# The next sequence's rows are combined behind the head pairs; late norms, bias and quantisation of X are rearranged

## What was changed

It is one diff with these parts:

- The next sequence's residual rows are fetched into XT and its 32 gathers issued by GpSimd during head pairs 5 and 6, instead of during the feed-forward tiles. DVE combines all rows and takes their statistics after its last row maximum, ahead of the projection.
- DVE refines the reciprocal roots of these rows after tile 2. ACT writes the normalised rows (ZN) after tiles 3 and 4 and the residual rows (XN, in the upper half of V) after tiles 5 and 6. GpSimd copies XN to X once the output has left X.
- ACT turns the normalised rows of the next sequence (`turned`) before the late layer norm, not after it.
- The projection's bias leaves PE: DVE computes 2X + bias ahead of the projection, and the residual addition takes that. The projection goes through the tiles in order.
- The statistics of both late layer norms are taken tile by tile behind the residual additions; only the aggregation stays at the end.
- X is quantised in four groups of two tiles, all ahead of the first product of the feed-forward layer. PE turns the tiles of X one by one, and ACT evacuates them along the way.

```diff
-        Xin = Vf[:, 2 * S:4 * S].rearrange("p (t d) -> p t d", t=TT)
+        XN = Vf[:, 2 * S:4 * S].rearrange("p (t d) -> p t d", t=TT)
+        Xin = XT[:, :, :].rearrange("p c s -> p (c s)").rearrange("p (t d) -> p t d", t=TT)
         Y1, Y2 = (v.rearrange("p (t d) -> p t d", t=TT) for v in (Qhf, Khf))
-        R, ZN = Xin, Y2
+        R, ZN = Y1, Y2
...
+            def fetch(b):
+
                 F["xin"].inc(pool.dma_start(
                     Xin, x_mid.rearrange("(n p) d -> p n d", p=P)[:, bass.ds(b * TT, TT), :]), by=16)
                 F["cp"].inc(pool.tensor_copy(posb[:, :, :], posy[:, bass.ds(b, 1), :, :].rearrange("p o k t -> p (o k) t")))
-                F["cp"].wait(pool, b, 1)
-                hold(pool, "pool")
                 F["svc"].inc(pool.tensor_copy(svb[:, :, :], sv[:, bass.ds(b, 1), :, :].rearrange("p o k t -> p (o k) t")))
-                for g in range(TT // 2):
+            def gathers(groups):
+
+                for g in groups:
                     for t in (2 * g, 2 * g + 1):
                         for k, dst in enumerate((Y1, Y2)):
                             F[f"gat{g}"].inc(pool.indirect_dma_start(
                                 dst[:, t, :], None, y_slot[:, :], bass.IndirectOffsetOnAxis(posb[:, k, t:t + 1], 0)), by=16)
-                F["xn"].wait(pool, b, TT)
+            def sequence(b, more):
+                F["xfree"].wait(pool, b, 1)
+                F["xw"].wait(pool, b, TT)
+                hold(pool, "pool")
+                F["xn"].inc(pool.tensor_copy(X[:, :, :], XN))
+                F["xn"].wait(pool, b, 1)
                 hold(pool, "pool")
                 F["vm"].inc(pool.memset(V[:, :, :, DH:32], 1.0))
...
                                 MR[at:at + TT, p % 2, :].bitcast(F32)), by=16)
+                    if more and p == 5:
+                        F["vv"].wait(pool, b, TT)
+                        F[f"stk{NB - 1}"].wait(pool, b, NP // NB * STK)
+                        hold(pool, "pool")
+                        fetch(b + 1)
+                        F["cp"].wait(pool, b, 1, 1)
+                        hold(pool, "pool")
+                        gathers((0, 1))
+                    if more and p == 6:
+                        gathers((2, 3))
...
+            def next_residual(rows):
+
+                for t in rows:
+                    F["xw"].inc(act.activation(XN[:, t, :], R[:, t, :], ACT.Identity, scale=rstd[:, 0, t:t + 1], bias=nmr[:, 0, t:t + 1]))
+
+            def turned(b, ahead):
+                for u in range(4):
+                    c, th = u // 2, u % 2
+                    F["trp"].wait(act, b, u + 1, ahead)
+                    F["xt"].inc(act.activation(XT[:, c, th * HALF:(th + 1) * HALF], PS[:, u, :], ACT.Identity,
+                                               scale=lnw[:, c:c + 1], bias=lnb[:, c:c + 1]))
...
                             evac_o(p - 1)
                 evac_o(NP - 1)
+                if more:
...
+                        ins = act.activation(XT[:, :, t * P:(t + 1) * P],
+                                             PS[:, 4 + k, t % 2 * D:(t % 2 + 1) * D].rearrange("p (c n) -> p c n", c=DC), ACT.Copy)
+                    F["xt"].inc(ins)
+                    if k == 0:
+                        act.preload_act_table_set("silu_and_others")
...
                     F["sg"].inc(act.activation(SGb.rearrange("p (a n) -> p a n", a=2), PS[:, 0:2, 0:IH], ACT.Silu))
                 silu(0)
-                turned_half(1)
                 for t in range(TT):
                     if t + 1 < TT:
                         silu(t + 1)
                     else:
                         act.preload_act_table_set("natural_log_exp_and_others")
...
+                                                   PS[:, 5, D:2 * D].rearrange("p (c n) -> p c n", c=DC), ACT.Copy))
                     if t:
                         F["dp"].wait(act, b, t)
                     act.activation(HT[:, 0:4, :], PS[:, 4, :].rearrange("p (c n) -> p c n", c=4), ACT.Copy)
                     act.activation(HT[:, 4, :], PS[:, 5, 0:P], ACT.Copy)
                     F["htv"].inc(act.activation(HT[0:I - 5 * P, 5, :], PS[0:I - 5 * P, 5, P:2 * P], ACT.Copy))
+                    if more and t in (3, 4):
+                        next_rows(b, 1, halves[t - 3])
+                    if more and t in (5, 6):
+                        next_residual(halves[t - 5])
                 if more:
-                    ahead_norm(b, 1)
+                    turned(b, 1)
                 late_norm(1)
...
                     o = PS[:, 6 + n % 2, 0:D]
                     for c in range(DC):
-                        pe.matmul(o, MT[:, c, t * P:(t + 1) * P], wproj[:, c, :], start=(c == 0), stop=False)
-                    F["pr"].inc(pe.matmul(o, ones_row[:, :], bproj_sb[:, :], start=False, stop=True))
+                        ins = pe.matmul(o, MT[:, c, n * P:(n + 1) * P], wproj[:, c, :], start=(c == 0), stop=(c == DC - 1))
+                    F["pr"].inc(ins)
...
-                    F["xq"].wait(pe, b, th + 1)
+                def x_tile_turn(t, bank, at):
+
+                    F["xq"].wait(pe, b, t // 2 + 1)
                     for c in range(DC):
-                        for q in range(4):
-                            ins = pe.transpose(PS[:, 4 * th + c, q * P:(q + 1) * P], XQv[:, 4 * th + q, c * P:(c + 1) * P], ident[:, :])
-                        F["trp"].inc(ins)
+                        ins = pe.transpose(PS[:, bank, at + c * P:at + (c + 1) * P], XQv[:, t, c * P:(c + 1) * P], ident[:, :])
+                    return ins
...
+                F["trp"].inc(x_tile_turn(1, 4, D))
                 gate_up(0)
-                turn_half(1)
-                F["xt"].wait(pe, b, 8)
+                F["trp"].inc(x_tile_turn(2, 5, 0))
                 for t in range(TT):
                     if t + 1 < TT:
                         gate_up(t + 1)
                     if t:
                         down(t - 1)
                     F["hq"].wait(pe, b, t + 1)
+                    if t == 0:
+                        F["xt"].wait(pe, b, 4 + 2)
+                    elif t + 2 < TT:
+                        F["xl"].wait(pe, b, t)
                     for c in range(IC):
                         k = min(P, I - c * P)
                         ins = pe.transpose(PS[0:k, 4 + c // 4, (c % 4) * P:(c % 4 + 1) * P], HQ[:, c * P:c * P + k], ident[:, :])
+                    if t + 3 < TT:
+                        ins = x_tile_turn(t + 3, 5, D)
                     F["htp"].inc(ins)
                 down(TT - 1)
...
...
-                def layer_norm(i, src):
-
-                    for rows in halves:
-                        row_statistics(src, rows, link)
-                    F["vel"].inc(dve.tensor_scalar(vl[:, :], mv[:, :, 1], LN_EPS, None, ALU.add))
+                def late_statistics(flow, t):
+
+                    F[flow].wait(dve, b, t + 1)
+                    hold(dve, "dve")
+                    return dve.bn_stats(stl[:, t, :], R2[:, t, :])
+
+                def late_norm(i, last, own):
+
+                    link(last)
+                    hold(dve, "dve")
+                    for t in range(TT):
+                        ins = dve.bn_aggr(mvl[:, t, :], stl[:, t, :])
+                    link(ins)
+                    F["vel"].inc(dve.tensor_scalar(vl[:, :], mvl[:, :, 1], LN_EPS, None, ALU.add))
...
-                        F["xd"].inc(dve.tensor_scalar(X[:, t, :], src[:, t, :], mv[:, t, 0:1], rl[:, t:t + 1],
+                    F["nml"].inc(dve.scalar_tensor_tensor(nl[:, :], mvl[:, :, 0], -1.0, rl[:, :], ALU.mult, ALU.mult))
+                    for t in range(own):
+                        F["xd"].inc(dve.tensor_scalar(X[:, t, :], R2[:, t, :], mvl[:, t, 0:1], rl[:, t:t + 1],
                                                       ALU.subtract, ALU.mult))
...
+                F["xn"].wait(dve, b, 1)
+                hold(dve, "dve")
+                for t in range(TT):
+                    ins = dve.scalar_tensor_tensor(X[:, t, :], X[:, t, :], 2.0, bproj_sb[:, :], ALU.mult, ALU.add)
+                F["x2"].inc(ins)
+                if more:
+                    for g in range(TT // 2):
+                        combine(b, 1, step, (2 * g, 2 * g + 1))
+                    ahead_variance(step)
+
                 def proj_add(n):
-                    t = tile_of(n)
                     F["pr"].wait(dve, b, n + 1)
                     if n == 0:
-                        F["xn"].wait(dve, b, TT)
-                        hold(dve, "dve")
-                    F["rr"].inc(dve.scalar_tensor_tensor(R2[:, t, :], X[:, t, :], 2.0, PS[:, 6 + n % 2, 0:D],
-                                                         ALU.mult, ALU.add))
+                        F["x2"].wait(dve, b, 1)
+                    F["rr"].inc(dve.tensor_tensor(R2[:, n, :], PS[:, 6 + n % 2, 0:D], X[:, n, :], ALU.add))
...
+                    if n >= 3:
+                        late_statistics("rr", n - 3)
                 proj_add(TT - 2)
```

(114 more changed lines are left out.)

55 lines of the change are left out of this document (24 added, 31 removed).

## What the kernel has to compute

```python
x = _layernorm(x + L0_attn(x, ...))
x = _layernorm(x + L0_ffn(x, Wg, W1, b1, W2, b2))       # top-2 of 8 experts
x = _layernorm(x + L1_attn(x, ...))                     # L1_attn(z) = z + out below
x = _layernorm(x + L1_ffn(x, w_gate, w_up, w_down))

# L1_attn
zn = (z - mu) / jnp.sqrt(var + 1e-05) * ln_w + ln_b
qkv = (zn @ W_qkv + b_qkv)                              # 16 heads of 16
attn = jax.nn.softmax(scores, axis=-1)
out = msa_cat @ W_proj + b_proj
return z + out

# L1_ffn
gate = fp4_linear(x, w_gate)                            # 256 -> 704
y = fp4_linear(x, w_up)
h = jax.nn.silu(gate) * y
return fp4_linear(h, w_down)                            # 704 -> 256; x and h quantised in blocks of 16
```

## Baseline

| engine | busy us | share of the span |
|---|---|---|
| PE (matmuls) | 1646.4 | 85% |
| DVE | 1273.3 | 66% |
| ACT | 821.5 | 42% |
| POOL | 247.0 | 13% |

### Its profile

One profiled execution on the slowest core, in us unless ns is written; L12 is line 12 of the kernel. 1 busy time (PEld: TensorE's weight loads), 2 busy tenths in 40 slices (PEclk: granted clock), 3 DMA queues, 4 the chain that ended last, 5 costly groups with the idle time before them and its releaser, 6 DMA issues.

```text
span 1941.7 us, 25619 instructions
## 1 busy us (share of the span) xinstructions
PE 1646.4 (85%) x7898; PEld 931.7 (48%) x7898; DVE 1273.3 (66%) x2488; ACT 821.5 (42%) x1231; POOL 247.0 (13%) x323
## 2 busy tenths in 40 slices
PE   5879999992999986879999686999985868999696
PEld 2758888881433334534333354433333534333364
DVE  3672322113799829958994687688938958896486
ACT  1302333321377652144777213266762143677321
POOL 0232222203000102100000030000001200100000
PEclk8979999995799998987999798799997987999898
DMA  3128777762322001032210020312000122220000
GB/s 119 65 79 249 248 229 228 228 175 73 64 34 35 2 1 44 23 68 34 38 18 2 1 66 23 66 24 35 12 1 30 36 49 40 35 34 2 1 1 22
DMA packets 86058, 122.93 MB, mean 63 GB/s; under 512 B 16458, under 2 KB 62668, under 8 KB 85916
## 3 DMA queue, kind: packets, MB, share of 16 engines
q1 hardware_dynamic: 73916, 97.79, 19.5%
q0 software_dynamic: 12000, 23.35, 4.3%
HBM read 76.71 MB, written 18.61 MB: 49 GB/s over the span
## 4 chain that ended last, share of the span: by engine, by line
PE 59%; DVE 26%; issue 7%; ACT 4%; DMA 2%; POOL 1%; DVEq 0%; SPq 0%; ACTq 0%; POOLq 0%
PE PS L857 11%; PE PS L900 10%; DVE MX L1331 10%; PE PS L782 7%; PE PS L794 7%; PE PS L835 3%; PE PS L977 3%; PE PS L887 2%; PE PS L987 2%; PE PS L944 1%; ACT Pb L628 1%; PE PS L733 1%; DMA Qs<-MR 1%; DVE qmx L1209 1%; PE PS L843 1%
## 5 line engine op out<-in xcount | busy, mean ns | idle before, releaser
L1331 DVE TENSOR_REDUCE MX<-PS 128x1 f32<-128x512 f32 x1024 | 636.2, 683 | 78.0 <-PE PS L857 77.0
L628 ACT ACTIVATE Pb<-PS 128x1024 f32<-128x1024 f32 x512 | 498.3, 1023 | 201.8 <-PE PS L887 201.0
L857 PE MATMUL PS<-Ks,Qs 48*128 48x512 f32 x1024 | 396.4, 488 | 33.7 <-DVE MX L1331 10.8
L857 PEld LDWEIGHTS PS<-Ks,Qs 48*128 48x128 f32 x1024 | 177.5, 198 | 359.4 <-DVE MX L1331 332.8
L887 PE MATMUL PS<-Qs,Ks 50*128 50x512 f32 x1024 | 309.7, 452 | 13.4 <-DMA Qs<-MR 8.1
L900 PE MATMUL PS<-Pb,V 128*32 128x512 f32 x2048 | 282.7, 625 | 2.7 <-ACT Pb L628 2.7
L887 PEld LDWEIGHTS PS<-Qs,Ks 50*128 50x128 f32 x1024 | 145.4, 193 | 65.7 <-ACT Pb L628 52.6
L1241 DVE TENSOR_TENSOR V<-PS,V 128x512 f32<-128x512 f32 x39 | 27.0, 692 | 204.4 <-PE PS L794 204.3
L492 POOL DMA_DIRECT2D Qs<-MR x128 | 65.8, 521 | 664.2 <-PE PS L887 300.5
L794 PE MATMUL PS<-Pb,OT 128*128 128x256 f32 x624 | 141.0, 380 | 0.0
L557 ACT ACTIVATE OT<-PS,b1t 128x256 f32<-128x256 f32 x156 | 65.4, 470 | 160.2 <-PE PS L782 160.2
(11 more groups left out here) (261 smaller groups left out, 1850.7 us busy)
## 6 DMA issues: line engine op xcount, KB each, us to landing
Pb<-W SPq DMA_DIRECT2D x78, 512.0 KB, 3.9
y_slot<-V SPq DMA_DIRECT2D x39, 256.0 KB, 3.9
Qs<-Qh SPq DMA_DIRECT2D x128, 64.0 KB, 2.3
Ks<-Kh SPq DMA_DIRECT2D x128, 64.0 KB, 2.3
V<-b SPq DMA_DIRECT2D x39, 128.0 KB, 3.6
V<-x_mid POOLq DMA_DIRECT2D x4, 1024.0 KB, 6.3
out<-X SPq DMA_DIRECT2D x4, 1024.0 KB, 4.6
OT<-xT SPq DMA_DIRECT2D x2, 1024.0 KB, 6.2
```

The lines of the kernel that those rows point to most:

```text
L628: F["ex"].inc(act.activation(Pb[:, kt % 2, 2 * qh:2 * qh + 2, :], PS[:, 2 * qh:2 * qh + 2, :], ACT.Exp, scale=0.25))
L857: F["slp"].inc(pe.matmul(PS[:, slot_bank(i), :], Qs[rows, p % NB, t * P:(t + 1) * P], Ks[rows, p % NB, kh * HALF:(kh + 1) * HALF], start=T ...
L1331: F["sld"].inc(dve.tensor_reduce(MX[:, p % 2, a, t, kh:kh + 1], PS[:, slot_bank(i), :], AX.X, ALU.max))
```

## Measured

The edit saved 3.3% of the run time.

The changed kernel takes 1877.36 us (median of 4 runs, 1872.82 to 1881.14) against 1940.32 us before in the same session: 0.9674 of the time, 95% interval 0.9642 to 0.9707, or 63.0 us less. Its trace has a span of 1872.7 us against 1941.7 us.

The account below looks back on a forecast made before the run. It took DVE to bound the feed-forward tiles and PE the projection. Per sequence with a successor 6.5 + 8 + 2 + 2.5 + 2.5 - 1, about 20 us, three times, plus 2 to 4: about 62 us, 1880 us (1860 to 1905).

Parts of the forecast that it names:

- combination and 2X + bias: Behind the last row maximum: roughly 15 us of DVE work fit into 18 us in which DVE has none.
- Tiles 6.5 us shorter: Feed-forward tiles: combination moves out, some smaller work comes in, saving about 6.5 us; PE near DVE's pace caps the gain.
- The boundary 8 us shorter: Between sequences: with turning first, Q and K follow the last down matmul after 3.5 us instead of 12.
- Q and K 2 us shorter: Q and K at the boundary: 2 us more saved from a clock that falls less.
- the bias matmuls: Projection, bound by PE: eight bias matmuls gone save about 2.5 us.
- the late norm, forecast at 2.5 us less: Late layer norms: interleaved statistics shorten each by about 2.5 us of 3.9.
- Missed in size: quantisation: Quantisation of X: four groups cost some 21 us against 18, a 2.14 us wait goes; no change, perhaps 1 us lost.
- The last sequence: The sequence without a successor: gains 2 to 4 us.
- The named risk: Head pairs: shifted phases run more of their 220 us at low clock, losing 18 us per sequence, about 1950 us; slower 0.04.

## Looking back

### Why the prediction was right

The forecast was 1880 us; the measured median is 1877.4 us. It added up 20.5 us for each of three sequences with a successor and 2 to 4 us for the last. That makes 63.5 to 65.5 us, which it put at about 62; measured were 63.0. The traced periods fell by 22.2, 20.2 and 16.1 us, and the last sequence by 8.6. The main steps were right, but the sum came out this close partly by luck, because the misses offset each other.

- **The main cause** is that DVE's combination of the next sequence's rows left the feed-forward tiles, which DVE paces, for a time in which DVE had nothing to do. With the combination put back into the tiles alone the kernel took 1920.6 us, 43 us more than the 1877.4 of the change (45.7 us by the traced tiles). By an estimate from the distances of the products some 32 of these 45.7 us are the combination, and the rest belongs to that kernel's own waits. No other part that was undone alone cost as much: the bias 20 us, ACT turning the next rows ahead of the late norm 6 us. The forecast named this step first. It said that combination and 2X + bias, some 15 us, would fit behind the last row maximum; they took 15.5 us there and left DVE 9.9 us idle.
- **Tiles 6.5 us shorter, with PE close to DVE's pace.** From the first product to the last they took 59.4 us instead of 66.1 in the second sequence, 6.7 us less. That PE comes close to DVE's pace showed as DVE's new waits of 0.2 to 0.5 us for PE's down matmul.
- **The boundary 8 us shorter because ACT turns the next rows before the late norm, and Q and K 2 us shorter by a clock that falls less.** Measured 8.5 and 2.4 us at the boundary behind the second sequence (7.5 us behind the third). The order on ACT is not all of it: with the turn put behind the norm again, the boundary was 5.1 us longer, not 8.5. The other 3.4 us came with the rest of the change, 2.5 of them because the statistics of the late norm are interleaved. PE ran Q and K at a granted clock of 1.00, where it had 0.85 before. Before, part of that time ran at 1.2 GHz, after 9.93 us without work; now all of it runs at 2.4 GHz, after 1.56 us. The Trainium skill, page "TensorE: Matmul & The Clock Gate", Part 1, says that the gate's ratio was measured at 4 of 8 and 8 of 8 only (1.2 and 2.4 GHz), never between. By that, 0.85 is a mixture over time, and the trace agrees: before, the weight loads of Q and K followed each other 0.86 us apart at first (1213.95 to 1214.81) and 0.43 us apart later (1218.46 to 1218.89).
- **Missed: what came back behind Q and K.** The forecast took the boundary's gain as final. Of the 10.9 us, 4.1 were lost again before the first exponential (3.9 and 3.3 us at the next two boundaries). With ACT's turn put behind the late norm again the boundary and Q and K took 7.0 to 7.2 us longer, but the stretch behind them 3.2 to 4.2 us less, so the order on ACT is worth a net 3.3 us per boundary. The cause is SyncE's order. It waits for the output store to land before it issues the twelve loads of the first stack. Counted from the last feed-forward addition, Q and K now start 8.5 us earlier (3.0 us instead of 11.5), but the store goes out only 1.3 us earlier (6.8 instead of 8.1). With that wait moved behind the loads the stretch fell from 37.3 to 33.6 us, which returns 2.9 to 3.7 us at each boundary. The kernel then took 1870.8 us; its interval overlaps that of the changed kernel, so the stretch shows the cause, and the total alone would not. The Trainium skill, page "DMA: Bandwidth & Descriptors", section "Anatomy of one DMA — SWDGE (gpsimd) path", says that a DMA engine never waits on a semaphore and that the issuing sequencer does. The trace agrees, since the first load's Q rows were done at 1175.31 us and it was issued at 1177.86, while with the wait moved it went out at 1175.39.
- **Missed in size: the bias matmuls.** The forecast gave 2.5 us to eight of them; they were worth 5.2 us. One costs PE 0.62 us, although its operand has a single row. With the bias on PE again the kernel took 1897.4 us, 20 us more. With the late norm, forecast at 2.5 us less and measured at 3.1, this made up for most of what came back.
- **Missed in size: quantisation.** The forecast called it no change and perhaps 1 us for a colder clock. Four groups instead of two cost 16.3 us to the start of the last and 5.3 after it, 21.6 against 19.8 us, so 1.8 us more. PE, idle for 8.5 us meanwhile, then ran tile 0 at a granted clock of 0.68, and the second product came 9.2 us after the first instead of 7.5. This 1.7 us is inside the tiles' 6.7. No run isolates it.
- **The last sequence** was to gain 2 to 4 us and gained 8.6 (361.0 to 352.4 us). The forecast gave no terms for it. The trace has the shorter projection with 5.2 us, the shorter norms at both ends with 3.1 and 2.4, Q and K with 2.8 and the head pairs with 2.2. Against them stand 3.3 us behind Q and K, 2.9 us of longer tiles, as it had no combination to lose, and 1.3 us of quantisation.
- **The named risk** was that the head pairs lose time by a shift of phases. In sum it did not show: 706.4 us in four sequences against 706.7 before. But single sequences differ by -2.2 to +2.7 us, and the third lost 2.7 us (180.4 against 177.7). That the total came within 3 us of the forecast is luck to this extent.

### What to carry to other kernels

Look for work of the engine that sets the pace of a stage and can run in another stage, and check the other stage for a stretch in which that engine has nothing to do, long enough for all of it. When a wait goes from an engine's path, follow the next thing that it needs back to the queue that issues it: here a store's landing, which had been hidden as long as PE was late, became the new limit. A matmul with one row cost PE more time here than one with 128, so a bias is cheaper in a residual that an idle engine can prepare.

### What the runs showed of the hardware

- A matmul with a single contraction row and 256 columns held PE for 0.62 us at a granted clock of 1.00, while two with 128 rows together took 0.96 us (1066.94 to 1067.90), 0.48 us each.
- PE kept a granted clock of 1.00 over 50 us of tiles that kept it busy for 49.1 us. It was 0.68 in the 9 us from 1090 to 1099, in which a wait of 8.51 us ended (at 1090.81), and 0.71 in the 25.5 us before them, of which PE was busy for 7.9.
- SyncE's queue issued one load of 64 KB about every 0.6 us. The twelve loads of a stack took 7.5 us to issue, with the first at 1177.86 us in the changed kernel and at 1175.39 with the wait moved.
- The eight head pairs of a sequence took 173.0 to 183.7 us in the traces of these six kernels, and 4.5 us of difference stand in a sequence ahead of which nothing was altered. One of the shortest (173.7 us) ran at a granted clock of 0.98 and the longest at 0.92, but 176.3 and 180.4 us were both measured at 0.95, so the clock alone doesn't order them.
